# Later first matmuls of the next tile, scales loaded ahead of weights, and separate banks for late attention blocks in a fused attention and feed-forward layer

## The edit

The two first chunks of the next tile move from between transposes and broadcast product to behind the product, and eight sub-products of the tile before take their place. The loads of seam scales, tokens and row scales move ahead of the reload of the first weights. The row maxima of block 0 of sequence 1 (and their exponentials) stand between the evictions of g. Attention blocks 10 to 15 get accumulation banks and destination buffers of their own; the second weights come in four quarters between their stores; GpSimd's adds to the output no longer wait for the late stores of sequence 1 until tile 3.

```diff
+N_SUBT = 8
+LATE = 10
+LATE_BANK = {10: (3, 4), 11: (0, 1), 12: (3, 4), 13: (0, 1), 14: (2, 3),
+             15: (6, 3)}
+        self.at_late = {10: wr[:, 2048:3072], 11: rs[:, 6152:7176],
+                        12: ag[:, 1024:2048], 13: ag[:, 2048:3072],
+                        14: ag[:, 3072:4096], 15: rs[:, 6152:7176]}
 # sp_program
+        self.sp_seam(sp)
+        for i in range(2):
+            sp.wait_ge(S["xq_st%d" % i], 16 * NB)
+        sp.wait_ge(S["o_ps"], NSEQ * NPAIR)
+        self.sp_xq(sp, 0)
+        self.sp_invbc(sp, 0)
         sp.wait_ge(S["zt_ps"], 2)
         sp.wait_ge(S["a1_ps"], 4 * NPAIR)
...
-        self.sp_xq(sp, 0)
-        self.sp_invbc(sp, 0)
-        self.sp_seam(sp)
-        for k in range(NPC):
+        for k in range(NPC - 1):
...
+        self.sp_at_late(sp, 10)
         self.sp_invbc(sp, 1)
-        for j in range(attn_done(NB - 1), NB):
-            self.sp_at_half(sp, j, 0)
-            self.sp_at_half(sp, j, 1)
-        for h in range(2):
-            sp.wait_ge(S["at_sh%d" % h], 16 * NB)
+        sp.wait_ge(S["wt_st0"], 16 * (N_SP1 + NPC) // 2)
+        self.sp_w2(sp, 0)
+        self.sp_tern_store(sp, 2 * NPC - 1)
+        self.sp_at_late(sp, 11)
+        sp.wait_ge(S["wt_st1"], 16 * (N_SP1 + NPC) // 2)
+        self.sp_w2(sp, 1)
+        self.sp_at_late(sp, 12)
+        self.sp_at_late(sp, 13)
         sp.wait_ge(S["m_fin"], 1)
+        self.sp_w2(sp, 2)
+        self.sp_at_late(sp, 14)
+        self.late_stored(sp, 10)
+        sp.wait_ge(S["a_ps"], 2 * (NB + 12))
+        self.sp_w2(sp, 3)
+        self.sp_at_late(sp, 15)
 # pe_ffn
-                for n in range(N_SUBH, N_SUB):
+                for n in range(N_SUBH, N_SUB - N_SUBT):
                     self.pe_sub(pe, gt - 1, *sub_of(n))
...
             if gt == 0:
-                self.pe_attn(pe, 1, NB - 1)
-            elif gt + 1 < NG:
-                self.pe_hidden(pe, gt + 1, 0)
-                self.pe_hidden(pe, gt + 1, 1)
+                pe.wait_ge(S["at_ev"], 2 * (NB + 13))
+                pe.wait_ge(S["h_seam"], NHP)
+                self.pe_hidden(pe, 1, 0)
+                self.pe_hidden(pe, 1, 1)
+            else:
+                for n in range(N_SUB - N_SUBT, N_SUB):
+                    self.pe_sub(pe, gt - 1, *sub_of(n))
             pe.wait_ge(S["m_dg"], gt + 1)
             pe.matmul(pb[7], self.ones, self.macc, start=True, stop=True
                       ).then_inc(S["m_bc"], 1)
             if gt == 0:
-                pe.wait_ge(S["at_ev"], 2 * NSEQ * NB)
-                pe.wait_ge(S["h_seam"], NHP)
-                self.pe_hidden(pe, 1, 0)
-                self.pe_hidden(pe, 1, 1)
-            for hc in range(Q_HC if gt + 1 < NG else NHC):
+                self.pe_attn(pe, 1, NB - 1)
+                for grp in (0, 1):
+                    for hc in range(NHC // 4):
+                        self.pe_sub(pe, 0, grp, hc)
+            elif gt + 1 < NG:
+                self.pe_hidden(pe, gt + 1, 0)
+                self.pe_hidden(pe, gt + 1, 1)
+            for hc in range(0 if gt else NHC // 4, Q_HC if gt + 1 < NG else NHC):
 # pe_attn: banks LATE_BANK[i], waits by pe_late_bank; pe_sub
-        if gt == 0 and grp < 2 and hc == NHC // 2:
-            pe.wait_ge(S["w2_ld1"], 32)
+        if gt == 0 and grp == 0 and hc % 8 == 0:
+            pe.wait_ge(S["w2_ld%d" % (hc // 8)], 16)
 # dve_third, after each second eviction of g (ScalarE's exponentials likewise)
+            if pr in (2, 4):
+                self.dve_rmax(ve, s, 0, pr // 2 - 1)
 # act_merged: last pair's centre ahead of the last ternary cast, then
+        self.act_late(ac, 10)
         self.act_silu0(ac, 4)
         ...
+        self.act_abs0(ac, 9)
+        self.act_tern(ac, 2 * NPC - 1)
+        self.act_abs0(ac, 10)
+        self.act_late(ac, 11)
         self.act_abs0(ac, 11)
         self.act_abs0(ac, 12)
+        self.act_late(ac, 12)
         self.act_abs0(ac, 13)
         self.act_abs0(ac, 14)
         ...
+        self.act_late(ac, 13)
+        self.act_late(ac, 14)
+    def act_late(self, ac, i):
+        S = self.S
+        g = NB + i
+        if i == 10:
+            ac.wait_ge(S["at_sh0"], 16 * LATE)
+            ac.wait_ge(S["at_sh1"], 16 * LATE)
+        elif i == 11:
+            ac.wait_ge(S["l_tp"], NSEQ * NB)
+        elif i == 15:
+            self.late_stored(ac, 11)
+        for h in range(2):
+            ac.wait_ge(S["a_ps"], 2 * g + h + 1)
+            ac.copy(self.at_late[i][:, h * 512:h * 512 + 512],
+                    self.pb[LATE_BANK[i][h]]).then_inc(S["at_ev"], 1)
 # act_ffn, casts of tile 0
+                if gt == 0 and p in (2, 4, 6):
+                    self.late_stored(ac, 11 + p // 2)
...
+                if gt == 0 and p == 2:
+                    self.act_late(ac, 15)
 # gp_program
-            gp.wait_ge(S["at_sh%d" % h], 16 * NB)
```

More of the change, by code:

```diff
@@ L53 @@
 ABS0_AT = {6: (0, 1), 7: (2,), 8: (3,), 9: (4,), 11: (5,), 12: (6,), 13: (7,),
-           14: (8,), 15: (9, 10)}
+           14: (8,)}
+LATE = 10
+LATE_BANK = {10: (3, 4), 11: (0, 1), 12: (3, 4), 13: (0, 1), 14: (2, 3),
+             15: (6, 3)}
+LATE_ST = {10: ("at_sh0", 11), 11: ("at_sh1", 11), 12: ("at_st0", 9),
+           13: ("at_st1", 9), 14: ("at_l14", 1), 15: ("at_l15", 1)}
 A1_STEPS = [(6, 2), (6, 3), (7, 0), (7, 1), (7, 2)]
@@ L314, in semaphores @@
         l_ps l_nm l_exp l_sm l_tp l_cp a_ps at_ev at_st0
-        at_st1 at_sh0 at_sh1
+        at_st1 at_sh0 at_sh1 at_l14 at_l15
         wa_ld0 wa_ld1 wa_abs tot_ps wsc wt_ld0 wt_ld1 wt_dv wt_gp wt_ac wt_st0 wt_st1
-        w1_ld w2_ld0 w2_ld1 xq_ld iv_ld h_ps sm_ps h_ev h_seam h_edge h_a1 h_a3
+        w1_ld w2_ld0 w2_ld1 w2_ld2 w2_ld3 xq_ld iv_ld h_ps sm_ps h_ev h_seam h_edge h_a1 h_a3
         h_t1 h_si h_sb h_ab h_mx m_fin m_tp m_dg m_bc q_ti q_cv yg yl ev_a ev_b r_x r_b
@@ L394, in sp_program @@
                          ).then_inc(S["w1_ld"], 16)
-        for i in range(2):
-            sp.wait_ge(S["xq_st%d" % i], 16 * NB)
-        sp.wait_ge(S["inv_st"], 32)
-        self.sp_xq(sp, 0)
-        self.sp_invbc(sp, 0)
-        self.sp_seam(sp)
-        for k in range(NPC):
+        for k in range(NPC - 1):
             self.sp_tern_store(sp, NPC + k)
@@ L408, in sp_program @@
         self.sp_xq(sp, 1)
[L409 to L415, removed]
-        self.sp_invbc(sp, 1)
-        for j in range(attn_done(NB - 1), NB):
-            self.sp_at_half(sp, j, 0)
-            self.sp_at_half(sp, j, 1)
-        for h in range(2):
-            sp.wait_ge(S["at_sh%d" % h], 16 * NB)
-        sp.wait_ge(S["m_fin"], 1)
[L423 to L427, removed]
+        self.sp_at_late(sp, 10)
+        self.sp_invbc(sp, 1)
+        sp.wait_ge(S["wt_st0"], 16 * (N_SP1 + NPC) // 2)
[6 more added lines that the diff above has]
+        self.sp_at_late(sp, 13)
+        sp.wait_ge(S["m_fin"], 1)
+        self.sp_w2(sp, 2)
[4 more added lines that the diff above has]
+        self.sp_at_late(sp, 15)
         for t in range(2, NG):
@@ L564, in sp_at_half, with sp_at_late, late_stored, sp_w2 @@
                      in_=self.at1[h]).then_inc(S["at_sh%d" % h], 16)
+    def sp_at_late(self, sp, i):
+        S = self.S
+        sp.wait_ge(S["at_ev"], 2 * (NB + i) + 2)
+        sp.dma_start(out=self.out_d[1, i * 128:i * 128 + 128, :],
+                     in_=self.at_late[i]).then_inc(S[LATE_ST[i][0]], 16)
+    def late_stored(self, eng, i):
+        name, n = LATE_ST[i]
+        eng.wait_ge(self.S[name], 16 * n)
+    def sp_w2(self, sp, q):
+        dst = self.w2hi if q // 2 else self.w2lo
+        c = slice(q % 2 * 4096, q % 2 * 4096 + 4096)
+        sp.dma_start(out=dst.bitcast(BF16)[:, c],
+                     in_=self.w2_sp[:, q * 4096:(q + 1) * 4096]
+                     ).then_inc(self.S["w2_ld%d" % q], 16)
     def sp_at_wait(self, sp):
@@ L964, in pe_attn @@
         pe.wait_ge(S["l_cp"], g + 1)
+        banks = LATE_BANK[i] if s and i >= LATE else (3, 4)
         for h in range(2):
-            if g:
+            if s and i > LATE:
+                self.pe_late_bank(pe, i, h)
+            elif g:
                 pe.wait_ge(S["at_ev"], 2 * (g - 1) + h + 1)
@@ L969, in pe_attn @@
                 ins = pe.matmul(
-                    self.pb[3 + h],
+                    self.pb[banks[h]],
                     self.s1t_of(s, i)[:, pr * 128:(pr + 1) * 128],
@@ L974, in pe_attn, with pe_late_bank @@
             ins.then_inc(S["a_ps"], 1)
+    def pe_late_bank(self, pe, i, h):
+        S = self.S
+        if i == 11:
+            pe.wait_ge(S["l_exp"], 2 * NSEQ * NB)
+        elif i == 14 and h == 0:
+            pe.wait_ge(S["l_cp"], NSEQ * NB)
+        elif i == 14:
+            pe.wait_ge(S["at_ev"], 2 * (NB + 12) + 1)
+        elif i == 15 and h == 0:
+            pe.wait_ge(S["h_ev"], NHP)
+        elif i == 15:
+            pe.wait_ge(S["at_ev"], 2 * (NB + 14) + 2)
+        else:
+            pe.wait_ge(S["at_ev"], 2 * (NB + i - 2) + h + 1)
     def s1t_of(self, s, i):
@@ L1116, in pe_hidden @@
```

(51 more changed lines are left out.)

## The computation

```python
def act_quant(x):
    scale = 127.0 / jnp.clip(jnp.max(jnp.abs(x), axis=-1, keepdims=True), 1e-05)
    return jnp.clip(jnp.round(x * scale), -128, 127) / scale

def _L0_attn_ref(x, ...):            # s1, s2, s3: softmaxes against landmarks
    out = s1 @ (z_star @ (s3 @ v))
    return out.transpose(0, 2, 1, 3).reshape(B, L, A) @ Wo + bo

def _L0_ffn_ref(x, w1, conv_w, conv_b, w2):
    h = bit_linear(x, w1)            # act_quant(x) @ weight_quant(w1).T
    h = depthwise_conv1d(h.transpose(0, 2, 1), conv_w, conv_b)   # 3 taps, along the tokens
    h = jax.nn.silu(h.transpose(0, 2, 1))
    return bit_linear(h, w2)

xn = _layernorm(x)
return x + _L0_attn_ref(xn, ...) + _L0_ffn_ref(xn, ...)
```

## The kernel as it stood

| | |
|---|---|
| median of 3 runs | 1741.04 us |
| profiled execution | 1739.14 us, span 1737.6 us |
| spans of the 8 cores | 1726.2 to 1737.6 us |
| TensorE matmuls busy | 1569.9 us (90%) |
| VectorE, ScalarE, GpSimd busy | 1311.0 (75%), 1134.6 (65%), 259.6 (15%) |
| TensorE busy 580 to 820 us (merged stage and what leads to it) | 208.48 of 240 us |
| TensorE busy 820 to 860 us (seam) | 24.48 of 40 us, granted clock 0.79 |
| TensorE busy in each 100 us from 1060 on | 97.34 us, granted clock 0.98 |

### One profiled run, no edit

How to read it: one execution, slowest core, us unless ns; L and a number is a source line. 1 busy time by engine, 2 the same in 40 slices (tenths; PEclk the granted TensorE clock), 3 DMA queues, 4 the chain that set the end, 5 groups by cost and what they waited for, 6 DMA issues and landing times.

```text
span 1737.6 us, 30402 instructions; the slowest of 8 cores (1726.2 to 1737.6 us)
## 1 busy us (share of the span) xinstructions
PE 1569.9 (90%) x9900; PEld 780.5 (45%) x9900; DVE 1311.0 (75%) x1927; ACT 1134.6 (65%) x1636; POOL 259.6 (15%) x274
## 2 busy tenths in 40 slices
PE   4888987999878879997799999999999999999988
PEld 2555553444445544443344444444444444444433
DVE  6865557888655668787579789798797896987970
ACT  4765555777554656777467677686776776867761
POOL 4622401112103201111001110011001100110001
PEclk9999998999999999999899999999999999999999
DMA  9954655898545454444699724555347256453524
GB/s 256 276 154 135 164 154 189 231 264 235 134 133 177 157 153 152 145 136 135 176 110 121 106 25 85 69 64 83 43 61 104 26 80 72 60 86 44 61 25 49
DMA packets 68682, 214.13 MB, mean 123 GB/s; under 512 B 7696, under 2 KB 14256, under 8 KB 62384
## 3 DMA queue, kind: packets, MB, share of 16 engines
q1 hardware_dynamic: 46512, 153.46, 29.1%
q0 software_dynamic: 22016, 58.73, 27.8%
HBM read 168.11 MB, written 86.00 MB: 146 GB/s over the span
## 4 chain that ended last, share of the span: by engine, by line
PE 74%; DVE 10%; issue 6%; DMA 5%; ACT 4%; SPq 1%; DVEq 0%; POOL 0%; ACTq 0%; POOLq 0%
PE pp L1131 25%; PE pp L1121 23%; PE pp L879 5%; PE pp L969 5%; PE pp L940 4%; PE pp L674 4%; PE pp L799 1%; DMA wr<-Wv 1%; DVE rs L1580 1%; DVE rs L1759 1%; DMA out<-wr 1%; PE pp L796 1%; DMA invseam<-inv_sp 1%; DVE cell L1576 1%; PE pp L805 1%
## 5 line engine op out<-in xcount | busy, mean ns | idle before, releaser
L1131 PE MATMUL pp<-wr,ag 128*128 128x512 fp8e4 x2048 | 486.6, 384 | 19.3 <-ACT ag L2082 19.3
L1121 PE MATMUL pp<-rs,wr 128*128 128x512 bf16 x2048 | 483.8, 380 | 4.5 <-DVE keep L1690 3.8
L1131 PEld LDWEIGHTS pp<-wr,ag 128*128 128x128 bf16 x2048 | 201.9, 99 | 272.3 <-issue 37.6
L1121 PEld LDWEIGHTS pp<-rs,wr 128*128 128x128 fp8e4 x2048 | 200.2, 98 | 247.6 <-issue 10.1
L2145 ACT ACTIVATE rs<-rs,cb_sb,cw_sb 128x512 f32<-128x512 f32 x256 | 194.5, 807 | 109.1 <-DVE rs L1683 108.4
L1683 DVE TENSOR_TENSOR rs<-pp,rs 128x1024 f32<-128x1024 f32 x128 | 156.4, 1222 | 80.5 <-PE pp L1121 77.8
L1641 DVE SCALAR_TENSOR_TENSOR rs<-rs,cw_sb 128x512 f32<-128x512 f32 x256 | 180.0, 744 | 0.3
L2111 ACT ACTIVATE hx<-rs 128x512 f32<-128x512 f32 x224 | 139.3, 628 | 47.7 <-DVE rs L1654 44.5
L2237 POOL DMA_DIRECT2D out<-rs x64 | 55.7, 1003 | 756.8 <-ACT rs L2099 730.1
L2082 ACT CAST ag<-rs 128x1024 bf16<-128x1024 int16 x128 | 133.8, 1045 | 45.0 <-DVE rs L1759 35.0
L1654 DVE SCALAR_TENSOR_TENSOR rs<-rs,cw_sb 128x512 f32<-128x512 f32 x224 | 157.7, 745 | 0.0
(11 more groups left out here) (192 smaller groups left out, 1903.5 us busy)
## 6 DMA issues: line engine op xcount, KB each, us to landing
wr<-w1T SPq DMA_DIRECT2D x32, 1024.0 KB, 6.4
wr<-w2T SPq DMA_DIRECT2D x32, 1024.0 KB, 6.6
rs<-x SPq DMA_DIRECT2D x32, 512.0 KB, 7.1
out<-x POOLq DMA_DIRECT2D x8, 2048.0 KB, 26.2
out<-bo POOLq DMA_DIRECT2D x8, 2048.0 KB, 26.7
out<-rs POOLq DMA_DIRECT2D x64, 256.0 KB, 6.1
xq_sp<-rs SPq DMA_DIRECT2D x32, 256.0 KB, 7.0
out<-rs SPq DMA_DIRECT2D x16, 512.0 KB, 4.0
```

The costliest lines, as they stand in the source:

```text
L1121: ins = pe.matmul(self.pb[bank], self.w1f[:, kc * DH + hc * 128: kc * DH + hc * 128 + 128], xq[:, kc], start=(kc == 0), stop=(kc == KC - 1))
L1131: return pe.matmul(self.pb[bank], self.h2q[:, hc * TT + tb * 128:hc * TT + tb * 128 + 128], self.w2_of(hc, half), start=(hc == 0), stop=(h ...
```

## Timing with the edit

The kernel now needs 2.1% more time.

The changed kernel took 1777.7 and 1779.1 us in its undisturbed runs, against a median of 1741.99 us (1739.3 to 1745.55, 4 runs) before: a ratio of 1.0208, 95% interval 1.0175 to 1.0241. It is slower by about 36 us, where 20 us less were forecast. (Two further runs, 1866.2 and 1916.6 us, had one die at a lower clock; such runs are left out of all ratios and medians here.)

What follows compares the result with a forecast made beforehand. TensorE was taken to bound the kernel, idling about 3 us a feed-forward tile. Savings of 15.5 + 3 + 3.5 = 22 us gave 1719; with 1.5 us off for contention, 1720.5 us, between 1714 and 1730.

Steps and rivals of the forecast that it cites:

- the term for contention: At the seam: accumulating adds start about 25 us earlier, beside the second weights' reload; 1.5 us taken off the saving.
- the strongest way to the other side: Adds and late stores delay four weight quarters over 22 us; TensorE waits in tile 0; about 1746 us; slower: chance 0.02.
- The seam: Between attention and tile 0: own banks and destinations let late blocks wait for no store; 15.5 us saved.
- The tile boundaries: Two chunks cover the 2.66 us wait, 2.3 us new wait for the maximum; 0.4 to 0.6 us each, some 3.
- The start of the merged stage: Seam scales loaded first end VectorE's 6.33 us wait; weights land when the token tile did; about 3.5 us saved.

## Looking back

### Why the prediction was wrong

**The main cause.** The change takes away a wait of GpSimd: its adds of x and bias to the output stood behind the last attention stores and now start 50 us earlier, inside the seam. There they fill the DMA engines beside short stores that SyncE, ScalarE and so TensorE wait for. With only that wait put back the changed kernel took 1731.04 us, ratio 0.9914 (0.9884 to 0.9945) to before, instead of 1.0208. With only that wait taken out of the kernel before, it took 1790.46 us, 1.0255. So three adds of 2048 KB cost about 50 us, the rest of the change gives back about 15, and the difference is the measured 36.

**The step that failed** is the term for contention: "I take 1.5 us off", worked out from no row. It measured 49.1 us. The start of the adds was mis-sized too: the forecast has them about 25 us earlier, and the first was issued at 812.72 us instead of 861.91, 49 us earlier. The collision was named as the strongest way to the other side, with a time of about 1746 and a chance of 0.02, both far too low, and with another victim: TensorE was to wait for the quarters of the second weights. It did so on two cores only, for 14.0 and 8.9 us. On all eight it waited longer for casts and evictions that attention stores held back (35.4 and 15.0 us on the slowest). The rows to size it were at hand, in the page and the timelines before:

```profile
out<-x POOLq DMA_DIRECT2D x8, 2048.0 KB, 26.2
822.45 0.42 SPq L574 DMA_DIRECT2D rs<-xq_sp  x1
824.38 0.80 SPq L412 DMA_DIRECT2D wr<-w_sp  x2
825.96 32.84 SPq L562 DMA_DIRECT2D out<-wr  x12
```

Such an add took 26.2 us from issue to landing. The longer of TensorE's two stalls in the seam, 9.32 us, already ended with a store that had 3 MB of loads issued ahead of it. The DMA engines were busy for 58% of 820 to 860 us. Three adds of 26 us each, laid over about 50 us of seam in which stores stand in the chain, leave little room for a cost of 1.5 us. After the change a store of 512 KB there took 29 us to land, against 7 to 8 with the adds held back, and the last ternary store, for which SyncE waits before it issues the next weights and stores, took 27.46 us, against 6.3 with the adds held back.

**The seam.** The forecast was that separate banks and destinations free ScalarE from the stores and save 15.5 us. With the adds held back, seam and tile 0 are 14.7 us shorter (156.6 to 141.9), so mechanism and size were right for quick stores. But "the late blocks wait for no store" was true only while stores land quickly: the first late copy still waits for the earlier stores, and the casts of tile 0 wait for the late ones, since these leave from the tile that the casts fill. With slow stores the wait was not removed but moved to a dearer place, 35.4 us at once.

**The tile boundaries.** The forecast was 0.4 to 0.6 us each, some 3 us for seven. TensorE now waits for the maximum as foreseen (2.3 us forecast), and no longer the 2.66 us for the first quantized piece; timeline after, boundary of tiles 1 and 2, to be laid beside the earlier trace rows:

```profile
1010.13 0.67 PE L1127 MATMUL pp<-idf_sb,rs 128*128 128x128 f32 x4 [2.21 <-DVE rs L1780]
1010.60 5.30 PE L1183 MATMUL pp<-wr,ag 128*128 128x512 fp8e4 x16
...
1015.74 1.02 PE L1140 MATMUL pp<-rs,ones_sb 128*128 128x512 f32 x2
1016.60 3.62 PE L1173 MATMUL pp<-rs,wr 128*128 128x512 bf16 x16
...
1020.05 2.32 PE L1183 MATMUL pp<-wr,ag 128*128 128x512 fp8e4 x10
```

Behind the hidden pair the sub-products start without a wait. Over the six boundaries the six kernels with the change's boundary took 693.8 to 694.5 us against 695.9 and 695.7 without it, 0.2 to 0.35 us each, about half of the forecast. The stretch from the last broadcast product to the end, which the forecast did not count, gained about 1.3 us (67.0 against 68.3). That the sum comes near 3 us is in part luck.

The 16 products behind the wait take 5.30 us, at a granted clock of 0.64 (part of them at the lower level of 1.2 GHz), where 16 take 3.62 at 2.4 GHz. So the new wait costs 1.7 us more than it shows. Before, the wait for the first cast was in most tiles followed by a loss of like size: 88 products took 20.60 us behind it at a later boundary, and 19.15 at the one of tiles 1 and 2. The gain at the end is of this kind: behind the last wait of 2.66 us, 256 products took 57.01 us before and 55.41 with the adds held back (core 5 of each).

**The start of the merged stage.** The forecast was 3.5 us saved, on the step that the weights would land when the token tile landed before. The wait for the seam scales did go, but TensorE then waited 3.9 to 9.5 us for the reload of the first weights (by core), and the stretch, 27.8 us before, took 29.0. Other kernels of the study with the new order took 26.8 to 28.6 and one with the old order 26.4, so the growth of 1.2 us is within their spread; the 3.5 us did not come. That step was wrong, by 4 to 5 us. With the adds held back, putting the first weights ahead of the tokens took 2.8 us off the stretch (28.6 to 25.8), which points to the queueing behind the 1 MB token tile; one such run does not settle it. The issue order after, SyncE on core 5:

```profile
627.43 3.44 SPq L620 DMA_DIRECT2D invseam<-inv_sp  x4
631.07 0.33 SPq L599 DMA_DIRECT2D rs<-xq_sp  x1
631.46 0.42 SPq L607 DMA_DIRECT2D rs<-inv_sp  x1
632.14 3.32 SPq L405 DMA_DIRECT2D wr<-w_sp  x2
```

The four tiny seam loads take 3.4 us to issue, and all that follows in SyncE's order is issued behind them.

**What stays open** is why an accumulating transfer holds the engines for longer than a plain one of the same size. The forty microseconds from 820 to 860 us in the kernel before, after, with the adds held back, and with plain copies that overwrite the output rows (us, busy time of each engine, granted clock, share of time that the DMA engines are busy, GB/s):

```profile
820.00:860.00 40.00, 24.48 (x92) 10.10 (x93) 15.34 (x21) 18.29 (x28) 0.00 (x0) 0.79 0.58 171
820.00:860.00 40.00, 20.96 (x84) 8.63 (x83) 14.38 (x21) 18.80 (x27) 2.06 (x2) 0.79 0.97 149
820.00:860.00 40.00, 36.22 (x168) 15.98 (x166) 29.31 (x36) 32.13 (x39) 0.27 (x1) 0.96 0.78 237
820.00:860.00 40.00, 27.78 (x126) 12.18 (x127) 24.53 (x31) 24.21 (x30) 1.24 (x2) 0.96 0.97 187
```

With the adds the DMA engines were busy for 97% and moved 149 GB/s; with plain copies of the same size they were as busy and moved 187; with neither, 78% and 237. With the plain copies 28.1 of the 49.1 us were still lost, so the adding is the smaller part of the cost (21.0 us). The Trainium skill says, in "DMA: Bandwidth & Descriptors", section "Issuing engines are not separate DMA queues", that transfers started by the scalar, sync or gpsimd engine run on the same 16 DMA engines and interleave. The runs here agree: transfers started by GpSimd stretched SyncE's stores from 7.4 to 29.1 us. The Trainium skill, on the same page, section "Rules for kernel authors", says that an accumulating DMA reads its destination and writes it later. That fits the plain copies being shorter (17.2 us against 29.9 for the first transfer), though no run here separates the read from the adding.

### What to carry to other kernels

A wait on an idle engine may be what keeps bulk transfers out of a stage where short stores stand in the chain: before it is relaxed, list what the released transfers will run beside, and size that from their time to landing and the DMA share of the stage, not as a remainder. Transfers that nobody waits for soon belong behind the last store that somebody waits for; here one wait put back turned a loss of 2% into a gain of 0.9%. In this program SyncE passes such a delay on: while it waited 27.46 us for one ternary store of 256 KB, the weight quarter and the attention stores behind it were not issued. A wait of this kind belongs on the list too. To give a block a buffer of its own does not end the wait for its store if the buffer lies in a tile that is filled soon after.

### What the runs showed of the hardware

Beside the stores and weight loads of the seam, three 2048 KB adds cost 49.1 us of the chain and plain copies of the same size 28.1; one add cost 12.1. Issuing a store 24 us earlier made the cast that needs it only 3.5 us earlier (902.27 to 898.77, slowest core of each), since the landing time of such stores grew from 29.1 to 46.1 us. A 256 KB store took 32.87 us to land beside the plain copies and 21.4 to 42.3 us (by core) beside the adds. After a wait of 2.21 us 16 matmuls took 5.30 instead of 3.62 us, at a granted clock of 0.64.
